# Another order of the work on every engine inside the layers, and weight transfers spread over the slots

### What does this kernel compute?

```python
for i in range(6):
    # local attention: 16 heads of 64, windows of 32 that also see the window before
    t = shift_tokens(x)                      # half of the features one token late
    q, k, v = split(t @ Wqkv[i])             # 128 x 3072
    q, k = l2norm(q) * qs[i], l2norm(k) * ks[i]
    q, k = rotate(q), rotate(k)              # cos, sin and a scale per position
    x = softmax(mask(q @ k.T * 8)) @ v @ Wo[i] + x
    # gated feed-forward
    t = shift_tokens(x)
    n = layernorm(t) * g[i] + b[i]
    a, gate = split(n @ W1[i] + b1[i])
    x = (a * gelu(gate)) @ W2[i] + b2[i] + x
```

### Which lines change?

The slots are cut at another place (an item's projections and scores now lie in one slot, the attention output and the feed-forward of the item before it in the same slot), and the order of the calls in all four engines' slots is new. Pieces that were one call, with a wait inside, are split so that other work can stand between them: the three steps of the norms' roots, the maxima and the subtraction ahead of the softmax, the reciprocals and the product with them, the gates, the logarithm and the exponential of the norms. The floor under the norms is a maximum over two columns (`tensor_reduce`) in place of `tensor_scalar`. The weight transfers of a layer go one by one, each behind one rotation of VectorE, in place of bursts. Lines taken out are not repeated here where the listing above has them.

```diff
+def load_output(sp, wo, w_o, wo_in, l, c):
+    sp.dma_start(wo[:, l % 2, c:c + QC // 2], w_o[l, :, c:c + QC // 2]).then_inc(wo_in[l % 2], 16)
+def load_hidden(sp, w1, w_1, ffn_in, l, c):
+    sp.dma_start(w1[:, l % 2, c:c + FC], w_1[l, :, c:c + FC]).then_inc(ffn_in[l % 2], 16)
+def load_last(sp, w2, fpar, w_2, ffn_par, ffn_in, l):
     for dst, src in ((w2, w_2), (fpar, ffn_par)):
         sp.dma_start(dst[:, l % 2], src[l]).then_inc(ffn_in[l % 2], 16)
...
+            def next_rotated(s, u):
+                sp.wait_ge(turned, NUN * (s + 1) + u + 1)
             for s in range(ITEMS):
                 l, h = s // 2, s % 2
                 move_values(s)
...
                 if h == 0 and l >= 1 and l + 1 < DEPTH:
...
+                    for u in range(3):
+                        next_rotated(s, u)
+                        load_projection(sp, w, w_qkv, w_in, l + 1, (3 + u,))
                     sp.wait_ge(x_ready, TT * l)
...
+                    load_output(sp, wo, w_o, wo_in, l + 1, 0)
+                    next_rotated(s, 3)
+                    load_output(sp, wo, w_o, wo_in, l + 1, QC // 2)
+                if h == 1 and l + 1 < DEPTH:
+                    for u in range(3):
+                        next_rotated(s, u)
+                        if l + 2 < DEPTH:
+                            load_projection(sp, w, w_qkv, w_in, l + 2, (u,))
+                        if l >= 1 and u < 2:
+                            sp.wait_ge(x_ready, TT * l)
+                            load_hidden(sp, w1, w_1, ffn_in, l + 1, FC * u)
+                    if l >= 1:
+                        next_rotated(s, 3)
+                        load_last(sp, w2, fpar, w_2, ffn_par, ffn_in, l + 1)
         @block.gpsimd
...
+            nc.gpsimd.memset(sums[:, :, 1], NORM_FLOOR).then_inc(floor_set, 1)
...
                     rotate_tables(nc, rots, rotb, qks, s // 2 + 1).then_inc(rot_ready, 1)
             def slot(s):
...
                 if s < ITEMS:
                     add_turned(s, 0)
                     add_turned(s, 1)
                     apply_norms(s, 0)
                     apply_norms(s, 1)
                     add_turned(s, 2)
...
+                    add_turned(s, 3)
+                    apply_norms(s, 2)
+                    apply_norms(s, 3)
+                    next_rotation(s)
+            for s in range(ITEMS + 1):
                 slot(s)
...
+            count = {}
+            def log_norms(s, p):
                 at = pair(p)
                 act.wait_ge(norm_floored, NG * s + p + 1)
...
+                count["log", p] = step.then(nc.scalar.activation(lns[:, at], nrm[:, 0, at], ACT.Ln, scale=LN_SCALE))
+            def guess_norms(s, p):
+                at = pair(p)
+                step.wait(count["log", p])
                 nc.scalar.activation(nrm[:, 2, at], lns[:, at], ACT.Exp, scale=-0.5, bias=lift[:]).then_inc(norm_guessed, 1)
             def square_deviations(s):
...
                 act.wait_ge(var_ready, s + 1)
                 step.then_wait(nc.scalar.activation(lnv[:], var_ps, ACT.Ln, bias=eps[:]))
                 nc.scalar.activation(rstd[:], lnv[:], ACT.Exp, scale=-0.5).then_inc(rstd_guessed, 1)
+            def square_deviation(s):
                 act.wait_ge(rstd_guessed, s + 1)
                 nc.scalar.activation(half_square[:], rstd[:], ACT.Square, scale=HALF_ROOT).then_inc(rstd_squared, 1)
...
                 nc.scalar.activation(gl[:, j, :], gate_ps[j], ACT.Gelu, bias=fpar[:, i, 3 + FC + j:4 + FC + j]).then_inc(gelu_ready, 1)
             def slot(s):
...
                 if s < ITEMS:
                     square(s, 0)
...
+                if s >= 1:
+                    probs(s - 1, 1)
                     copy_pT(s - 1, 0)
...
+                if s < ITEMS:
+                    square(s, 1)
+                if s >= 1:
+                    copy_pT(s - 1, 1)
+                if s < ITEMS:
+                    log_norms(s, 0)
+                    guess_norms(s, 0)
+                    square(s, 2)
+                if s >= 1:
+                    copy_oT(s - 1, 0)
+                if s < ITEMS:
+                    square(s, 3)
+                if s >= 1:
+                    copy_oT(s - 1, 1)
+                if s < ITEMS:
+                    log_norms(s, 1)
+                if s >= 1:
+                    square_deviations(s - 1)
+                if s < ITEMS:
+                    guess_norms(s, 1)
+                    copy_qk(s, 0)
+                if s >= 1:
+                    guess_deviation(s - 1)
+                if s < ITEMS:
+                    copy_qk(s, 1)
+                if s >= 1:
+                    square_deviation(s - 1)
+                if s < ITEMS:
+                    copy_values(s, 0)
+                if s >= 1:
+                    load_gelu(s - 1)
+                    gelu(s - 1, 0)
+                    gelu(s - 1, 1)
+                if s < ITEMS:
+                    copy_qk(s, 2)
+                if s >= 1:
+                    gelu(s - 1, 2)
+                if s < ITEMS:
+                    copy_values(s, 1)
+                    copy_qk(s, 3)
+                if s >= 1:
+                    load_exp(s - 1)
+                if s < ITEMS:
+                    probs(s, 0)
+            for s in range(ITEMS + 1):
                 slot(s)
...
             step = Steps(dve, v_step)
+            dve.wait_ge(floor_set, 1)
...
             def sum_squares(s, p):
                 dve.wait_ge(squared, NUN * s + 2 * p + 2)
                 need(dve, scaled, NUN * (s - 1) + 2 * p + 2)
...
+                nc.vector.tensor_reduce(sums[:, pair(p), 0],
                                         sq[:, 2 * p:2 * p + 2, :].rearrange("p k (h d) -> p (k h) d", d=HD), AX.X, ALU.add).then_inc(norm_done, 1)
             def floor_norms(s, p):
                 at = pair(p)
                 dve.wait_ge(norm_done, NG * s + p + 1)
...
+                nc.vector.tensor_reduce(nrm[:, 0, at], sums[:, at, :], AX.X, ALU.max).then_inc(norm_floored, 1)
+            count = {}
+            def root_square(s, p):
                 v, t, y = (nrm[:, i, pair(p)] for i in range(3))
                 dve.wait_ge(norm_guessed, NG * s + p + 1)
...
+                count["square", p] = step.then(nc.vector.tensor_tensor(t, v, y, ALU.mult))
+            def root_error(s, p):
+                v, t, y = (nrm[:, i, pair(p)] for i in range(3))
+                step.wait(count["square", p])
+                count["error", p] = step.then(nc.vector.scalar_tensor_tensor(t, t, -0.5, y, ALU.mult, ALU.mult))
+            def root(s, p):
+                v, t, y = (nrm[:, i, pair(p)] for i in range(3))
+                step.wait(count["error", p])
                 nc.vector.scalar_tensor_tensor(y, t, 1.5, y, ALU.add, ALU.mult).then_inc(root_ready, 1)
+            def maxima(s, G):
+                need(dve, pt_ready, NG * (s - 1) + G + 1)
+                dve.wait_ge(s_ready, NG * s + G + 1)
+                count["maxima", G] = step.then(nc.vector.tensor_reduce(mx[:, G, :], scb[G].rearrange("p (g k) -> p g k", k=KW), AX.X, ALU.max))
             def center(s, G):
...
+                step.wait(count["maxima", G])
                 s3 = scb[G].rearrange("p (g k) -> p g k", k=KW)
...
                 nc.vector.tensor_tensor(pr[:, G, :].rearrange("p (g k) -> p g k", k=KW), s3,
                                         mx[:, G, :].unsqueeze(2).to_broadcast([P, UH, KW]), ALU.subtract).then_inc(centered, 1)
+            def invert_sums(s, G):
+                dve.wait_ge(o_ready, NG * s + G + 1)
+                ov = attn[:, 2 * G:2 * G + 2, 0:4 * VW].rearrange("p b (h v) -> p b h v", v=VW)
+                need(dve, ot_ready, NG * (s - 1) + G + 1)
+                count["inverse", G] = step.then(nc.vector.reciprocal(rden[:, G, :, :].unsqueeze(3), ov[:, :, :, HD:VW]))
             def take_o(s, G):
...
+                step.wait(count["inverse", G])
                 ov = attn[:, 2 * G:2 * G + 2, 0:4 * VW].rearrange("p b (h v) -> p b h v", v=VW)
...
                 nc.vector.tensor_tensor(O[:, UH * G:UH * G + UH, :].rearrange("p (b h) d -> p b h d", b=2), ov[:, :, :, 0:HD],
                                         rden[:, G, :, :].unsqueeze(3).to_broadcast([P, 2, UH // 2, HD]), ALU.mult).then_inc(o_read, 1)
...
                 nc.vector.tensor_tensor(Xm[LO, i, at(h)], X[LO, i, at(h)], y_ps[LO, :], ALU.add)
                 nc.vector.tensor_tensor(Xm[HI, i, late(h)], X[HI, i, late(h)], y_ps[HI, :], ALU.add).then_inc(xm_ready, 1)
...
+            def scale_deviations(s):
                 i = s // 2 % 2
                 dve.wait_ge(ffn_in[i], 16 * 4 * (s // 4 + 1))
                 dve.wait_ge(rstd_guessed, s + 1)
                 step.then(nc.vector.scalar_tensor_tensor(dev_ps, dev_ps, fpar[:, i, 0:1], rstd[:], ALU.mult, ALU.mult))
+            def norm_x(s):
+                i = s // 2 % 2
                 dve.wait_ge(rstd_squared, s + 1)
```

(129 more changed lines are left out.)

104 lines of the change are left out of this document (3 added, 101 removed).

### What does the profiler show before the change?

One profiled execution on the slowest core, in us unless ns is written; L12 is line 12 of the kernel. 1 busy time (PEld: TensorE's weight loads), 2 busy tenths in 40 slices (PEclk: granted clock), 3 DMA queues, 4 the chain that ended last, 5 costly groups with the idle time before them and its releaser, 6 DMA issues.

```text
span 332.8 us, 10803 instructions; the slowest of 8 cores (326.4 to 332.8 us)
## 1 busy us (share of the span) xinstructions
PE 290.1 (87%) x4409; PEld 202.1 (61%) x4409; DVE 234.9 (71%) x552; ACT 208.3 (63%) x434; POOL 135.6 (41%) x182
## 2 busy tenths in 40 slices
PE   7899887887999989999899999999988999997862
PEld 2565453334776767657576676776756767675752
DVE  2664994593978869688696977869786696885223
ACT  4546794244586684957748677585864858667250
POOL 4720000075653637437454472636725355262000
PEclk9658998999999999999999999999999999999765
DMA  5799000001013063220812209050170201002000
GB/s 105 168 302 291 17 2 0 2 0 50 4 45 119 1 177 106 79 85 2 235 47 79 86 1 274 8 160 5 41 241 2 66 2 35 20 2 65 4 0 16
DMA packets 14671, 24.50 MB, mean 74 GB/s; under 512 B 2739, under 2 KB 6750, under 8 KB 14622
## 3 DMA queue, kind: packets, MB, share of 16 engines
q1 hardware_dynamic: 13968, 23.58, 24.7%
q10 hardware_dynamic: 654, 0.22, 0.3%
HBM read 18.08 MB, written 0.13 MB: 55 GB/s over the span
## 4 chain that ended last, share of the span: by engine, by line
PE 30%; issue 17%; ACT 16%; DVE 11%; POOL 7%; ACTq 0%; POOLq 0%; DVEq 0%
PE tb L1188 5%; PE rawb L1118 5%; DVE nrm L995 4%; ACT L883 3%; PE attn L1132 3%; PE attn L1177 3%; PE tb L1209 3%; PE tb L1217 3%; PE attn L1148 2%; DVE O L1026 2%; POOL part L820 2%; POOL part L821 2%; POOL part L827 2%; ACT V L897 2%; ACT sq L858 2%
## 5 line engine op out<-in xcount | busy, mean ns | idle before, releaser
L820 POOL TENSOR_TENSOR part<-cs 128x256 f32<-128x256 f32 x48 | 34.8, 726 | 125.5 <-DVE cs L990 125.5
L990 DVE TENSOR_TENSOR cs<-rawb,rots 128x1024 f32<-128x1024 f32 x48 | 58.6, 1221 | 6.9 <-ACT sq L858 6.5
L827 POOL TENSOR_TENSOR part<-part,nrm 128x512 f32<-128x512 f32 x48 | 49.5, 1042 | 33.4 <-DVE nrm L1010 31.6
L1118 PE MATMUL rawb<-w,X 128*128 128x512 f32 x96 | 50.4, 608 | 1.8 <-PEq L109 1.1
L858 ACT ACTIVATE sq<-rawb 128x512 f32<-128x512 f32 x48 | 28.5, 593 | 14.3 <-PE rawb L1118 14.3
L821 POOL TENSOR_TENSOR part<-cs 128x256 f32<-128x256 f32 x48 | 34.8, 726 | 0.0
L995 DVE TENSOR_REDUCE nrm<-sq 128x16 f32<-128x1024 f32 x24 | 29.1, 1214 | 3.7 <-ACT sq L858 3.7
L1132 PE MATMUL attn<-idf,part 128*128 128x128 f32 x192 | 27.8, 277 | 2.0 <-POOL part L827 2.0
L1148 PEld LDWEIGHTS attn<-kT,qT 64*32 64x32 f32 x1536 | 22.5, 107 | 11.3 <-ACT kT L891 9.2
L1169 PEld LDWEIGHTS attn<-Vs,pT 64*32 64x32 f32 x768 | 23.8, 110 | 8.6 <-ACT pT L906 8.3
L911 ACT ACTIVATE OT<-attn 128x512 f32<-128x512 f32 x24 | 14.3, 595 | 23.5 <-PE attn L1177 23.5
(11 more groups left out here) (208 smaller groups left out, 598.7 us busy)
## 6 DMA issues: line engine op xcount, KB each, us to landing
w<-w_qkv_dram SPq DMA_DIRECT2D x36, 256.0 KB, 4.4
Vs<-V SPq DMA_DIRECT2D x12, 390.0 KB, 3.6
w<-w_dram SPq DMA_DIRECT2D x18, 192.0 KB, 4.1
wo<-w_o_dram SPq DMA_DIRECT2D x12, 256.0 KB, 5.2
Vs<-V SPq DMA_DIRECT2D x6, 130.0 KB, 4.3
g_wqk_in<-g_qk_dram SPq DMA_DIRECT2D x2, 256.0 KB, 5.2
qks<-qk_scale_dram SPq DMA_DIRECT2D x1, 384.0 KB, 5.2
rotb<-rot_dram SPq DMA_DIRECT2D x1, 256.0 KB, 3.5
```

Source lines behind the costliest of these rows:

```text
L820: nc.gpsimd.tensor_tensor(dst[:, :, 0, :], c[:, :, 0, :], t[:, :, 1, :], ALU.add)
L827: nc.gpsimd.tensor_tensor(p3, p3, nrm[:, 2, UH * u:UH * u + UH].unsqueeze(2).to_broadcast([P, UH, HD]), ALU.mult).then_inc(scaled, 1)
L990: nc.vector.tensor_tensor(dst, src, tab, ALU.mult).then_inc(turned, 1)
L1118: mm(rawb[:, u % 2, :], X[:, l % 2, at(s % 2)], w[:, l % 2, UW * UNITS[u]:UW * UNITS[u] + UW], start=True, stop=True).then_inc(raw_ready, 1)
```

### What were the times without the change?

| what | before |
|---|---|
| median of 3 runs | 332.24 us (331.6 to 333.18) |
| profiled execution, its own time | 334.58 us |
| span of that execution, slowest core (core 3) | 332.8 us |
| TensorE busy (matmuls) | 290.1 us, 87% |
| VectorE busy | 234.9 us, 71% |
| ScalarE busy | 208.3 us, 63% |
| GpSimd busy | 135.6 us, 41% |
| chain that ended last, by engine | TensorE 30%, issue 17%, ScalarE 16%, VectorE 11%, GpSimd 7% |

### What was predicted before the run?

TensorE, nearly full in the layers, was taken as the bound, its gaps of some 17.4 us as the ceiling. Sum: 332.2 - 5.1 - 3.2 - 2.0 + 4 = 325.9 us; predicted 326 us, range 320 to 333.5.

### Did it help?

New time over old: 0.966, so faster.

The kernel after takes 321.9 us (median of 4 runs, 321.48 to 322.66) against 332.41 us before (331.6 to 333.18): ratio 0.966, 95% interval 0.9627 to 0.9694, so 10.5 us are gone. The spans of the 8 cores went from 326.4 to 332.8 us to 317.3 to 320.9 us.

The account below looks back on a forecast made before the run.

Parts of the forecast that it names:

- TensorE bounds the layers and its gaps are the ceiling: In the layers TensorE is nearly full; closing its gaps, 1.45 us a slot, can win at most some 17.4 us.
- The factors' wait for the GELU: Factors waiting for the first GELU: other work before the factors and a later second values copy remove all 5.1 us.
- The transposition of the attention output O: Its 6.5 us wait for VectorE: earlier weighing and first product for O bring O sooner; half counted, 3.2 us.
- The transposition of the probabilities: Its 6.1 us wait: the second exponential now precedes the copy of the first transposition; a third counted, 2.0 us.
- 4 us against it: Loss: weighing lacks the projection covering the second transposition's copy; normalisation factor waits behind one more copy of keys.
- The paced transfers take no time from TensorE: Weight transfers sent one by one instead of in bursts were counted at nothing in TensorE's sum.
- The way to the other side: Later values copy delays their DMA move, so the earlier weighing waits: 0.6 us a slot, about 336 us; slower 0.16.
- The new floor under the norms: The changed floor was said to take no time from TensorE in the sum.

### Why was the prediction right in direction, and where its steps missed?

**The main cause.** Two things, each worth more with the other, made the kernel 10.5 us faster. The new order alone, with the weights in their old bursts, took 328.4 us, 4.0 us less than before; the paced transfers alone, in the old order, 329.7 us, 2.7 us less by the medians and 1.9 us by the ratio; both together 321.9 us. The order takes 0.75 us off each regular slot of the layers (20.17 to 19.42 us between two loads of the GELU table, on all cores, with bursts or without) by closing gaps of TensorE, which bounds the layers: its matmuls now fill 23.44 us of 24 where they filled 22.27. Most of that is the attention output: with the weighing behind the third projection and VectorE's products for the output O behind the rotation again, as before, the slot was 20.03 us and the kernel took 327.7 us. The second gain is one long slot, in which TensorE stood waiting for its own instructions. In the median of the 8 cores it stood 3.6 us above the regular slots before, 1.1 us with pacing alone, 4.1 us with the new order alone, and 0.05 us with both.

**TensorE bounds the layers and its gaps are the ceiling** (counted as 1.45 us a slot, 17.4 us in all). Right in kind. The size came from a stretch of 24 us, which is not a whole number of slots: over just one, from 177.00 to 197.17 us, the matmuls fill 18.91 us of 20.17, so the gap is 1.26 us, and the order won 0.75 us of it. The one long slot lies outside the stretch and was not counted.

**The factors' wait for the GELU, 5.1 us, counted as gone** (the factors are the products that the gates multiply). The wait did go to nothing. But with the gates, the factors and the second copy of the values in their old order again it did not come back, and the slot grew by 0.23 us only, by a wait for GpSimd of 0.26 us; the time was 323.4 us. So the step named the wait rightly, while the part that was to close it is not shown to have closed it, and is worth about half of what was counted: 2.5 us over 11 distances. Another wait grew meanwhile, the last product's for the gated values, from 0.9 to 2.9 us.

**The transposition of the attention output O, counted at 3.2 of its 6.5 us.** The wait fell to 0.5 us. With the weighing of the values and VectorE's products for O in their old places again it came back, and the slot grew by 0.61 us, 6.7 us over 11 distances. Sized at half of its worth. The 6.5 us were also not one thing: 11 waits of about 0.4 us for VectorE, and one of 2.0 us that was the long slot's stop.

**The transposition of the probabilities, counted at 2.0 us.** The wait fell from 6.1 to 1.6 us, and with ScalarE's copy of the first half ahead of the second exponential again the slot grew by 0.18 us, 2.0 us over 11 distances. Right in the slot; the total moved by 1.0 us only, to 322.9 us, and the intervals overlap. The three parts undone singly sum to 1.02 us a slot, more than the 0.75 us that they win together, so they share some of it.

**4 us against it, for the weighing without its cover and the later normalisation factor.** Not seen at that size: the weighing waited for its copy once, for 1.0 us, in the profiled core, and the gates' wait for the normalised values rose from 2.4 to 3.1 us. Some of it stands in two of the 11 distances, in which the weighing waited for its copy or for the moved values: they won only 0.25 and 0.34 us instead of 0.75.

**The paced transfers take no time from TensorE.** This is the step that failed, and the greatest reason why 326 us were forecast and 321.9 came: pacing took 1.9 to 2.7 us off the old order and 6.5 us off the new one. What it shortens is a stop of TensorE for which no engine was to blame: in one slot the matmuls stood for 1.5 to 3.1 us ahead of the first transposition of O, behind a burst that (core 4) kept the DMA engines busy for 0.70 of their time or more. On all 8 cores TensorE went on 1.2 to 1.5 us after a packet on the queue for instructions had ended. Cutting 14 filling products of the first slot into 56, which moves TensorE's later instructions 84 places on, brought that slot from 21.1 to 24.5 us down to 20.17 us on all cores, with the bursts in place, and the time to 328.8 us in one run. So TensorE waited for its own program. The burst is only a part of it: with pacing alone the stop was still 1.5 to 1.75 us. Under the new order it went to 0.28 us or less, as the third projection now stands between the weighing and that transposition and the packet has come by then; with the weighing put back it was 1.4 to 1.6 us again, transfers paced. The Trainium skill, "Runtime: NRT & Kernel Launch", section "Instruction fetch mechanics", says that a sequencer fetches the next page over a DMA queue of its own while it runs the current one, mostly hidden. The trace agrees for most of the 35 packets of 0.57 MB in all, and shows where it is not hidden. What the 1.2 to 1.5 us between packet and restart hold, no run shows.

**The way to the other side, the weighing waiting for the values' move by DMA.** The wait exists, but in at most three slots of a core and not in each: none before, up to 1.9 us a core after. With the bursts under the new order it was 1.9 to 5.6 us, in up to six slots. Together with the longer stop, 2.1 to 4.4 us, that is why pacing is worth more under the new order, which copies the values later and needs a DMA queue that has room. The 336 us of this way do not follow from its 0.6 us a slot: over 12 slots these are 7.2 us, which on the forecast of 326 us give 333 us.

**How much was luck.** The order was counted at 6.3 us net. It measured 4.0 us with the bursts and 7.8 us without them, and pacing, counted at nothing, made the difference. That the time came within 4.1 us of the forecast does not bear out the single terms. The new floor under the norms, also counted at nothing, was not undone in any run.

### What carries over to other kernels?

Where every slot is alike, measure an order by the distance between two marks that occur once a slot: it repeats to hundredths of a us, shows which slot is not like the others, and separates a gain in all slots from a stop in one. A wait that the profile lists is not the price of the part that seems to cause it: undoing one part at a time brought back a wait of 0.53 us a slot at a cost of 0.61 us, one of 0.40 us at a cost of 0.18 us, and one of 0.46 us not at all, at a cost of 0.23 us. A stop without a releaser, or one that ends well after its named releaser, on an engine with a long unrolled program is to be held against the packets of the instruction queue: spread bulk transfers evenly, and look at what work stands ahead of that place.

### What did the runs show of the hardware that was not expected?

TensorE can stand waiting for its own instructions in an unrolled program, and a burst of weights makes the stop longer: stops without a releaser of 2.3 to 3.1 us on five of eight cores before, of 3.3 to 4.4 us on six with the bursts under the new order. A burst is not needed. In the kernel after, the weighing of the last slot stops for 0.9 to 1.2 us on six cores. On core 1 the DMA engines carry nothing there but one packet of instructions:

```profile
293.00:294.00 1.00, 1.00 (x85) 1.00 (x73) 0.53 (x2) 0.00 (x0) 0.00 (x0) 1.00 0.00 0
294.00:295.00 1.00, 0.21 (x14) 0.04 (x3) 0.37 (x1) 0.00 (x0) 0.00 (x0) 1.00 0.00 0
```

This packet runs from 292.98 to 293.98 us, and TensorE goes on at 295.40 us, 1.42 us later. Ahead of the stop it starts 85 matmuls and 73 weight loads in one us; that such short instructions outrun the packets is a reading that no run tested.

VectorE's small steps of the norms' roots became slower although the same work is done. In the kernel after, with GpSimd beside them (start, duration):

```profile
167.02 0.72 POOL L846 TENSOR_TENSOR part<-cs 128x256 f32<-128x256 f32 x1
167.12 0.66 DVE L1050 SCALAR_TENSOR_TENSOR nrm<-nrm 128x16 f32<-128x16 f32 x1
```

and in the kernel before, with GpSimd idle between 189.45 and 190.22 us:

```profile
189.75 0.17 DVE L1009 SCALAR_TENSOR_TENSOR nrm<-nrm 128x16 f32<-128x16 f32 x1
```

The step of 16 elements a partition takes 0.66 us and ends within 0.04 us of GpSimd's operation; over the execution its mean went from 197 to 420 ns. In the kernel after, the 11 of its 24 steps that meet no operation of GpSimd take 0.16 to 0.17 us, the 13 that meet one 0.65 us in the median; before, one of 24 met one. The Trainium skill, "SBUF — State Buffer", section "SBUF: two separate sides", says that VectorE's operations with two SBUF inputs and GpSimd's that read SBUF lock a shared port pair for a whole instruction, and the one that comes second waits; these rows agree. The new order has more of this contention than the old one and is faster all the same, as TensorE's gaps, not VectorE's, set the slot. No run took the contention away, so what it still costs is open.
